# Combine weights spread into two PSUM banks in turn, and the last sums in two banks

## The chip, the cores and the metric

One core of a Trainium2 chip runs the kernel. The metric is device microseconds for one execution, lower is better. The profile names five engines: PE (TensorE: matmuls, with PEld for its weight loads), DVE (VectorE), ACT (ScalarE), POOL (GpSimd) and SP (SyncE, which issues DMAs).

## The reference

The kernel computes two layers over x of shape 8 x 128 x 128. Each layer adds a gated attention over a context and then a gated feed-forward part. The change touches only the end of layer 1: the layer norm of the attention's output, and the mixture of experts that follows.

```python
x = x + tanh(g_xattn[1]) * _ln(out @ Wo, lno_s, lno_b)      # second attention
xf = _layernorm(x)                                           # 1024 rows of 128
scores = softmax(xf @ gate_w.T)                              # 16 experts
# groups of 4 experts: the 2 best groups by the sum of their 2 best scores (+gate_b),
# then the 2 best experts in them; combine = their scores at their places, else 0
h  = silu(xf @ We1 + be1) * (xf @ We3 + be3)                 # 16 experts of 64 columns
y  = einsum('te,ted->td', combine, h @ We2 + be2)
z  = (silu(xf @ ws1 + bs1) * (xf @ ws3 + bs3)) @ ws2 + bs2   # shared experts
x = x + tanh(g_ffn[1]) * (y + z)
```

## The kernel before

The 8 batches are worked in two groups of four; a group is a tile of 128 partitions x 512. Each engine has its own program, written out by hand in the order in which it runs; semaphores (`then_inc`, `wait_ge`) tie the programs together. There is no scheduler: an instruction that waits holds up all that stands behind it on its engine.

The experts' part runs over 18 tiles m, nine for each group g: the first of the nine (n = 0) is the shared experts, the other eight are two experts each. One tile takes these steps:

- PE `moe_up(m)`: three matmuls for `h1` and three for `h3` into the banks 0 to 3 (each product is made of three, lines 476 to 478).
- ACT `silu(m)` (line 1102), then DVE `gated(m)`: `su` = (h3 + bias) * silu (line 1550), and for n > 0 a second multiplication by the combine weights (line 1556, semaphore `g_raw`).
- PE `moe_spread_weights(m)` (line 798) has put these weights into a bank: a matmul with a selector that copies each row's two weights over 64 partitions each. Before, the bank is always 4, so the spread of a tile waits until DVE has read the spread of the tile before (`g_raw`).
- PE `moe_down(m)` (line 809): four products, eight matmul records, added up in bank 6 (group 0) or bank 7 (group 1).

PE runs them in the order up(m), spread(m), down(m - 2). Between the tiles of group 0 the engines work the gate of group 1, which needs the attention's output of group 1. Its chain runs through four engines:

1. DVE `output_spread(1)` (mean and variance, lines 1209 to 1214), POOL a power, DVE `output_scaled(1)` (lines 1466 and 1473), DVE `moe_spread(1)`, POOL a power, DVE `moe_scaled(1)` (line 1224), which makes `xh`.
2. PE `moe_rows(1)` transposes `xh` (line 764), ACT copies it (`x3_hi`), DVE `moe_rows(1)` makes its low part (line 1566), PE `moe_logits(1)` (twelve small matmuls).
3. DVE `gate_start(1)` (lines 1497 and 1498), ACT the exponential (line 1188, which needs another table than silu), DVE `gate_probs`, `gate_pairs`, `gate_groups`, `gate_lower`, `gate_experts` (line 1535 makes `comb`).
4. PE `moe_weights(1)` transposes `comb` (line 778), ACT and DVE copy it in two parts, and only then can `spread(10)` and the second group's gated sums run.

Before the change, attention output of group 1 stays in bank 7 and DVE reads it there, so `moe_down(9)`, the first that adds into bank 7, waits for `o_norm`. At the end DVE adds the sums to x in two instructions of two batches each (line 1647), and SP stores each half (line 342).

Of the kernel before, what the change touches and what calls it, by code (L numbers as in the profile page):

```python
# [4 lines left out]
P = 128  # L5
# [10 lines left out]
STEPS = NG * PAIRS  # L16
# [17 lines left out]
ROWS_1, NULL_1 = 3, 5  # L34
UNITS = {**{k: [("k", k)] for k in range(6)}, **{k: [("v", k - 6)] for k in range(6, 13)},
         13: [("k", 6), ("v", 7)], 14: [("k", 7)]}
UNITS_ACT = (2, 3, 11, 12, 13, 14)


# [10 lines left out]
MISC = misc_order()  # L50
# [10 lines left out]
def gated_layers(nc, x, ctx_in, ctxT_in, wredT_in, cols_in, rows_in, w1_in, w2_in, wqT_in, wkT_in,  # L61
# [6 lines left out]
    with ExitStack() as stack:  # L68
# [227 lines left out]

        def up_bank(u):
            return 3 + (u + 1) % 3 if u < 18 else 4 + 2 * (u % 2)

        def h1_bank(m):  # L300
            return 2 * (m % 2)
# [172 lines left out]
        def _(pe):  # L474
# [306 lines left out]
            def moe_up(m):  # L781
                g, n = divmod(m, 9)
                c = (n + 8) % 9
                if m >= 2:
                    pe.wait_ge(silu_done, m - 1)
                product(bank[h1_bank(m)][:, :], [w[:, c, :] for w in we1s], x3T[g]).then_inc(h1_full, 1)
                if m >= 2:
                    pe.wait_ge(su_done, m - 1)
                product(bank[h3_bank(m)][:, :], [w[:, c, :] for w in we3s], x3T[g]).then_inc(h3_full, 1)

            def moe_spread_weights(m):
                g, n = divmod(m, 9)
                if n:
                    k = 8 * g + n - 1
                    pe.wait_ge(c_ready, g + 1)
                    if k:
                        pe.wait_ge(g_raw, k)
                    pe.matmul(bank[4][:, :], selr[:, (n - 1) * P:n * P], cTs[g][:, :], start=True,
                              stop=True).then_inc(cb_full, 1)

            def moe_down(m):
                g, n = divmod(m, 9)
                if n:
                    pe.wait_ge(g_raw, 8 * g + n)
                else:
                    pe.wait_ge(su_done, m + 1)
                    pe.wait_ge(ld["we2"], 16)
                for b in range(GB):
                    mm = pe.matmul(bank[6 + g][:, b * P:(b + 1) * P], graw[m % 3][:, b * P:(b + 1) * P],  # L809
                                   we2[:, (n + 8) % 9, :], start=(n == b == 0), stop=(n == 8),  # L810
                                   skip_group_check=True)
                mm.then_inc(dn1_done, 1)

            def moe_bias(g):
                pe.wait_ge(misc_read, misc_uses(f"cT_{g}"))
                for b in range(GB):
                    pe.matmul(bank[6 + g][:, b * P:(b + 1) * P], cTf[g][:, b * P:(b + 1) * P], be2[:, :],
                              start=False, stop=False, skip_group_check=True)

            pe.wait_ge(sm_ready, NG)  # L820
# [83 lines left out]
            for m in range(1, 20):  # L904
                if 3 <= m < 18:
                    moe_up(m)
                if m == 1:
                    moe_up(2)
                if m == 10:
                    moe_weights(1)  # L910
                    moe_down(8)
                if m < 18:
                    moe_spread_weights(m)
                if m in (2, 11):
                    pe.wait_ge(*((oT_sb, STEPS) if m == 2 else (o_norm, 2)))
                if m >= 2 and m != 10:
                    moe_down(m - 2)
                if m == 4:
                    moe_rows(1)
                if m == 5:  # L920
                    moe_logits(1)
                if m in (4, 13):
                    moe_bias(m // 13)

        @block.scalar
        def _(act):
# [164 lines left out]
                                       bias=nm[:, s % 2, i:i + 1],  # L1091
                                       accum_out=rs[:, s % 2, i:i + 1]).then_inc(exp_done, 1)

            def output_copy():
                act.wait_ge(o_full, 1)
                copy(z[0], b4(7)).then_inc(o_read, 1)

            def silu(m):
                act.wait_ge(h1_full, m + 1)
# [49 lines left out]
            for k in range(AHEAD, STEPS + 2):  # L1149
                if 1 <= k <= STEPS:  # L1150
                    probabilities(k - 1)
                if k >= 3:
                    attended_out(k - 3)
                if k in UNITS_ACT:
                    for kind, n in UNITS[k]:
                        second_out(kind, n)
                if k == PAIRS + 3:
                    output_copy()
                if k + 1 < STEPS:
                    query_out(k + 1)  # L1160
                if k == ROWS_1:
                    attention_rows(1)
                if k == NULL_1:
                    null_score_copy(1)
                if k == 14:
                    act.wait_ge(misc_full, misc_uses("x3_0"))
                    copy(x3T[0][0], bank[5][:, :]).then_inc(x3_hi, 1)
                if k == 15:
                    act.wait_ge(misc_read, misc_uses("lg_0"))
                    act.activation(ex[:, :, :], sh[:, :, :], ACT.Exp).then_inc(ex_ready, 1)  # L1170
                if k >= 16:
                    silu(k - 16)
                if 4 <= k < 10:
                    m, third = divmod(k - 4, 3)
                    act.wait_ge(ld["moe"], 32)
                    high((we1s, we3s)[m], (we1raw, we3raw)[m], slice(3 * third, 3 * third + 3), (we_hi, 1))
            attended_out(STEPS - 1)
            high_part(0)
            combine_copy(0)
            for m in range(1, 18):  # L1180
                if 2 <= m < 18:
                    silu(m)
                if m == 4:
                    act.wait_ge(misc_full, misc_uses("x3_1"))
                    copy(x3T[1][0], bank[5][:, :]).then_inc(x3_hi, 1)
                if m == 6:
                    act.wait_ge(misc_read, misc_uses("lg_1"))
                    act.activation(ex[:, :, :], sh[:, :, :], ACT.Exp).then_inc(ex_ready, 1)
                if m == 10:
                    high_part(1)  # L1190
                    combine_copy(1)

        @block.vector
        def _(dve):
# [258 lines left out]
                dve.tensor_copy(p0T, bank[5][0:HEADS, :]).then_inc(misc_read, 1)  # L1453

            def output_of(g):
                return (lambda b: b4(7)[:, b, :]) if g else (lambda b: z[0][:, b, :])

            def output_spread(g):
                dve.wait_ge(*((out_done, STEPS) if g else (o_read, 1)))
                spread(output_of(g), 1.0, EPS1)  # L1460

            def output_scaled(g):
# [80 lines left out]
            def gated(m):  # L1543
                g, n = divmod(m, 9)
                dve.wait_ge(silu_done, m + 1)
                dve.wait_ge(h3_full, m + 1)
                if m >= 3:
                    dve.wait_ge(dn1_done, m - 2)

                dve.scalar_tensor_tensor(su[m % 2] if n else graw[m % 3], bank[h3_bank(m)][:, :],  # L1550
                                         col(C_BE3 + (n + 8) % 9), sa[m % 2], op0=ALU.add,
                                         op1=ALU.mult).then_inc(su_done, 1)
                if n:
                    dve.wait_ge(cb_full, 8 * g + n)
                    dve.wait_ge(su_done, m + 1)
                    dve.tensor_tensor(graw[m % 3], su[m % 2], bank[4][:, :], op=ALU.mult).then_inc(g_raw, 1)  # L1556

            def moe_output(g):
                dve.wait_ge(dn1_done, 9 * (g + 1))
# [57 lines left out]
            for m in range(1, 18):  # L1617
                gated(m)
                if m == 1:
                    output_spread(1)  # L1620
                if m == 2:
                    output_scaled(1)
                    moe_spread(1)
                if m == 3:
                    moe_scaled(1)
                if m == 4:
                    moe_rows(1)
                if m == 5:
                    gate_start(1)
                if m == 6:  # L1630
                    gate_probs(1)
                    gate_pairs(1)
                if m == 7:
                    gate_groups(1)
                    gate_lower(1)
                if m == 8:
                    gate_experts(1)
                if m == 9:
                    low_part(1)
                if m == 12:  # L1640
                    moe_output(0)
            dve.wait_ge(dn1_done, 18)
            dve.wait_ge(xb4_ready, NG)
            for half in range(2):
                pair_of = slice(2 * half, 2 * half + 2)
                rows_half = xr[:, GB + 2 * half:GB + 2 * half + 2, :]
                dve.scalar_tensor_tensor(rows_half, b4(7)[:, pair_of, :], tg[:, 3:4], rows_half,
                                         op0=ALU.mult, op1=ALU.add).then_inc(x4_ready, 1)


# [64 lines left out]
```

## Time and profile before

| | |
|---|---|
| median of 3 timed runs | 255.6 us (255.48, 255.6, 256.9) |
| the profiled execution's own time | 256.99 us |
| its span, first to last instruction | 255.2 us |
| PE busy | 229.6 us, 90% of the span |
| DVE busy | 172.1 us, 67% |
| ACT busy | 137.8 us, 54% |
| POOL busy | 76.3 us, 30% |
| mean granted TensorE clock | 0.993 |

The profiled execution has 1.79 us outside its span. The change acts in the last 59 us of the span, from about 196 us on. A busy share is an average; what a step is worth is read from the waits of its own stretch.

### The profile page before, as it was taken

Reading aid. Unit: us, or ns where it says so; the run is one execution under the profiler, and the core shown is the slowest. Engines: PE = TensorE matmul, PEld = TensorE weight load, DVE = VectorE, ACT = ScalarE, POOL = GpSimd, SP = SyncE. Lnnn points to the kernel's source line nnn. Section 1 sums busy time; section 2 is a strip of 40 time slices with the busy share of each in tenths; the row PEclk is TensorE's granted clock in tenths of the full one; section 3 lists DMA queues with packets and bytes.
Section 4 is the critical chain, followed back from the end, with each engine's and each line's share of the span. In section 5 each row is a group of like instructions: output and inputs, shape, how many; then the busy total and the mean of one; then the engine's idle time right before and its main releaser. Section 6 shows DMA issues by size and latency. Waiting matters only on the chain.

```text
span 255.2 us, 4933 instructions
## 1 busy us (share of the span) xinstructions
PE 229.6 (90%) x1718; PEld 185.9 (73%) x1718; DVE 172.1 (67%) x486; ACT 137.8 (54%) x439; POOL 76.3 (30%) x116
## 2 busy tenths in 40 slices
PE   0877999999999989899999998898899869999994
PEld 0454488888998856788878786677778658777884
DVE  2788998436432467775677747886797894786553
ACT  2476764564482667767677766786552212723220
POOL 5133584001300055355555535343450130000000
PEclk9999999999999999999999999999999989999999
DMA  6980000000000500000000000002000000000101
GB/s 214 364 323 1 3 0 1 3 0 0 3 0 3 185 1 4 1 3 0 3 0 4 0 4 0 0 3 94 3 0 1 3 0 0 0 4 0 41 0 44
DMA packets 3084, 8.36 MB, mean 33 GB/s; under 512 B 610, under 2 KB 1012, under 8 KB 3060
## 3 DMA queue, kind: packets, MB, share of 16 engines
q1 hardware_dynamic: 2772, 7.72, 8.3%
q8 instruction: 14, 0.23, 0.4%
q10 hardware_dynamic: 288, 0.33, 0.4%
q14 instruction: 10, 0.08, 0.1%
HBM read 7.52 MB, written 0.52 MB: 32 GB/s over the span
## 4 chain that ended last, share of the span: by engine, by line
PE 61%; DVE 22%; ACT 7%; issue 5%; POOL 2%; DMA 1%; DVEq 0%; POOLq 0%; ACTq 0%
PE bank L649 9%; PE bank L476 8%; PE bank L478 7%; PE bank L477 7%; PE bank L730 4%; PE bank L809 4%; PE bank L703 4%; PE bank L694 4%; PE bank L717 3%; DVE stats L1209 3%; ACT ctx L1090 2%; DVE kT L1556 1%; DVE kT L1550 1%; POOL rstd L363 1%; ACT tiles L928 1%
## 5 line engine op out<-in xcount | busy, mean ns | idle before, releaser
L928 ACT ACTIVATE tiles<-bank 128x512 f32<-128x512 f32 x34 | 20.8, 612 | 25.3 <-PE bank L478 20.9
L1441 DVE COPY turned_raw<-bank 128x512 f32<-128x512 f32 x32 | 22.0, 686 | 17.1 <-PE bank L703 16.9
L363 POOL TENSOR_TENSOR rstd<-ve,mhalf 128x4 f32<-128x4 f32 x12 | 12.2, 1017 | 54.7 <-DVE ve L1214 54.7
L1102 ACT ACTIVATE kT<-bank,cols 128x512 f32<-128x512 f32 x18 | 12.4, 687 | 29.9 <-PE bank L478 29.9
L476 PE MATMUL bank<-turned,ups 128*128 128x512 f32 x60 | 28.1, 468 | 0.0
L1045 ACT ACTIVATE tiles<-bank,cols 128x512 f32<-128x512 f32 x24 | 16.5, 687 | 20.5 <-PE bank L478 20.2
L649 PE MATMUL bank<-w,tiles 128*128 128x128 f32 x192 | 25.5, 277 | 0.0
L649 PEld LDWEIGHTS bank<-w,tiles 128*128 128x128 f32 x192 | 24.3, 191 | 1.7 <-issue 0.2
L478 PE MATMUL bank<-turned,ups 128*128 128x512 f32 x60 | 23.6, 394 | 0.0
L477 PE MATMUL bank<-turned,ups 128*128 128x512 f32 x60 | 23.5, 392 | 0.0
L1090 ACT ACTIVATE tiles<-bank,nm 128x128 f32<-128x128 f32 x64 | 22.4, 378 | 0.1
L1090 ACT ACTIVATE ctx<-bank,nm 128x128 f32<-128x128 f32 x64 | 22.4, 382 | 0.0
L426 POOL TENSOR_TENSOR tiles<-tiles,rr 128x512 f32<-128x512 f32 x16 | 16.3, 1040 | 16.6 <-DVE rr L1435 16.6
L809 PEld LDWEIGHTS bank<-late_raw,kT 128*128 128x128 f32 x144 | 19.3, 199 | 1.1
L1550 DVE SCALAR_TENSOR_TENSOR kT<-bank,cols,kT 128x512 f32<-128x512 f32 x18 | 13.5, 749 | 9.7 <-ACT kT L1102 9.6
L426 POOL TENSOR_TENSOR ctx<-ctx,rr 128x512 f32<-128x512 f32 x16 | 16.3, 1040 | 11.0 <-DVE rr L1435 11.0
L809 PE MATMUL bank<-late_raw,kT 128*128 128x128 f32 x144 | 19.5, 283 | 0.0
L1423 DVE TENSOR_REDUCE nmx<-bank 128x4 f32<-128x512 f32 x16 | 11.0, 687 | 11.6 <-PE bank L694 11.6
L694 PE MATMUL bank<-kT,tiles 64*128 64x128 f32 x256 | 17.8, 279 | 0.4 <-ACT tiles L928 0.4
L694 PEld LDWEIGHTS bank<-kT,tiles 64*128 64x128 f32 x256 | 16.1, 188 | 2.6 <-ACT tiles L928 2.5
L717 PE MATMUL bank<-turned_raw,v 128*64 128x128 f32 x256 | 17.5, 279 | 0.0
L385 POOL TENSOR_TENSOR ups<-ups_raw,ups 128x384 fp32r<-128x384 f32 (+1 forms) x9 | 10.3, 1143 | 22.9 <-ACT ups L928 22.9
(229 smaller groups left out, 532.5 us busy)
## 6 DMA issues: line engine op xcount, KB each, us to landing
ups_raw<-in_we SPq DMA_DIRECT2D x2, 576.0 KB, 4.1
ups_raw<-in_w SPq DMA_DIRECT2D x1, 768.0 KB, 8.9
w<-in_w SPq DMA_DIRECT2D x1, 768.0 KB, 11.4
late_raw<-in_we SPq DMA_DIRECT2D x1, 576.0 KB, 3.6
xr<-in_x SPq DMA_DIRECT2D x2, 256.0 KB, 3.6
ctx<-in_ctx SPq DMA_DIRECT2D x1, 512.0 KB, 5.7
late_raw<-in_wkT SPq DMA_DIRECT2D x1, 512.0 KB, 6.5
ups_raw<-in_wvT SPq DMA_DIRECT2D x1, 512.0 KB, 9.4
```

The costliest lines, as they stand in the source:

```text
L426: pool.tensor_tensor(pr[s % 2][r], pr[s % 2][r], bc(rr[:, s % 2, 4 * r:4 * r + 4], P), op=ALU.mult).then_inc(pn_ready, 1)
L476: pe.matmul(dst, a[0], b[0], start=start, stop=False, skip_group_check=True)
L477: pe.matmul(dst, a[0], b[1], start=False, stop=False, skip_group_check=True)
L478: return pe.matmul(dst, a[1], b[0], start=False, stop=stop, skip_group_check=True)
L649: mm = pe.matmul(bank[6 + g][:, b * P:(b + 1) * P], hraw[u % 4][:, b * P:(b + 1) * P], w2[:, (j + 8) % 12, :], start=(j == b == 0), stop=( ...
L694: mm = pe.matmul(bank[2 * (s % 2) + r][:, batch], qT[s % 2][half, batch], kT[half, hp, batch], start=False, stop=True, skip_group_check=True)
L717: mm = pe.matmul(bank[6][half, batch], v[:, b, hp, half], pT[s % 2][r][:, batch], start=True, stop=True)
L809: mm = pe.matmul(bank[6 + g][:, b * P:(b + 1) * P], graw[m % 3][:, b * P:(b + 1) * P], we2[:, (n + 8) % 9, :], start=(n == b == 0), stop=( ...
L928: return act.activation(dst, src, ACT.Copy, **kw)
L1045: act.activation(hraw[u % 4], bank[up_bank(u)][:, :], ACT.Relu, bias=col(C_B1 + (u % 12 + 8) % 12)).then_inc(h_raw, 1)
L1090: act.activation(pr[s % 2][r][:, b, :], b4(2 * (s % 2) + r)[:, b, :], ACT.Exp, bias=nm[:, s % 2, i:i + 1], accum_out=rs[:, s % 2, i:i + 1] ...
L1441: dve.tensor_copy(pT[s % 2][r], bank[4][:, :]).then_inc(pT_sb, 1)
```

## The change

Five things are changed.

1. The combine weights of the tiles 3, 5 and 7 are spread into bank 7, the other tiles' stay in bank 4. A spread waits for the last reader of its own bank. The tiles 10 to 17 keep bank 4.
2. So that bank 7 is free, ACT copies the attention output of group 1 out of it (`output_copy(1)`, into `z[1]`), between two copies that it makes anyway. DVE's `output_spread(1)` and `output_scaled(1)` read `z[1]`.
3. The gate of group 1 has one step in each tile on DVE: `moe_spread` moves from m = 2 to 3, `moe_scaled` from 3 to 4, `moe_rows` from 4 to 5, `gate_start` from 5 to 6. `gate_probs` and `gate_pairs` stay at 6, the rest too.
4. On PE `moe_rows(1)` moves from the end of m = 4 to m = 5, between up and spread, and `moe_logits(1)` from the end of m = 5 to m = 6, likewise. ACT copies `x3` at m = 5 where it did at 4.
5. Group 1's sums lie in bank 7 for its first two batches and in bank 5 for the others. The last `moe_down` signals after its second batch and again at its end, and DVE's two last instructions wait for one each.

```diff
+CB_BANK = {1: 4, 2: 4, 3: 7, 4: 4, 5: 7, 6: 4, 7: 7, 8: 4, **{m: 4 for m in range(10, 18)}}
...
+        def expert_tiles(m):
+            return 8 * (m // 9) + m % 9
+
+        def moe_rows_of(g, b):
+            return bank[6 if g == 0 else 7 if b < 2 else 5][:, b * P:(b + 1) * P]
...
             def moe_spread_weights(m):
-                    k = 8 * g + n - 1
                     pe.wait_ge(c_ready, g + 1)
-                    if k:
-                        pe.wait_ge(g_raw, k)
-                    pe.matmul(bank[4][:, :], selr[:, (n - 1) * P:n * P], cTs[g][:, :], start=True,
+                    earlier = [t for t in CB_BANK if t < m and CB_BANK[t] == CB_BANK[m]]
+                    if earlier:
+                        pe.wait_ge(g_raw, expert_tiles(earlier[-1]))
+                    if m == 3:
+                        pe.wait_ge(o_read, 2)
+                    pe.matmul(bank[CB_BANK[m]][:, :], selr[:, (n - 1) * P:n * P], cTs[g][:, :], start=True,
...
             def moe_down(m):
-                    mm = pe.matmul(bank[6 + g][:, b * P:(b + 1) * P], graw[m % 3][:, b * P:(b + 1) * P],
-                                   we2[:, (n + 8) % 9, :], start=(n == b == 0), stop=(n == 8),
+                    mm = pe.matmul(moe_rows_of(g, b), graw[m % 3][:, b * P:(b + 1) * P],
+                                   we2[:, (n + 8) % 9, :], start=(n == 0 and b in (0, 2 * g)), stop=(n == 8),
                                    skip_group_check=True)
+                    if m == 17 and b == 1:
+                        mm.then_inc(dn1_done, 1)
...
+                if m == 5:
+                    moe_rows(1)
+                if m == 6:
+                    moe_logits(1)
                 if m == 10:
                     moe_weights(1)
                     moe_down(8)
                 if m < 18:
                     moe_spread_weights(m)
                 if m in (2, 11):
-                    pe.wait_ge(*((oT_sb, STEPS) if m == 2 else (o_norm, 2)))
+                    pe.wait_ge(*((oT_sb, STEPS) if m == 2 else (g_raw, expert_tiles(7))))
+                if m == 11:
+                    pe.wait_ge(misc_read, len(MISC))
                 if m >= 2 and m != 10:
                     moe_down(m - 2)
-                if m == 4:
-                    moe_rows(1)
-                if m == 5:
-                    moe_logits(1)
...
-            def output_copy():
-                act.wait_ge(o_full, 1)
-                copy(z[0], b4(7)).then_inc(o_read, 1)
+            def output_copy(g):
+                act.wait_ge(*((out_done, STEPS) if g else (o_full, 1)))
+                copy(z[g], b4(7)).then_inc(o_read, 1)
...
             attended_out(STEPS - 1)
             high_part(0)
+            output_copy(1)
             combine_copy(0)
...
-                if m == 4:
+                if m == 5:
                     act.wait_ge(misc_full, misc_uses("x3_1"))
                     copy(x3T[1][0], bank[5][:, :]).then_inc(x3_hi, 1)
...
             def output_of(g):
-                return (lambda b: b4(7)[:, b, :]) if g else (lambda b: z[0][:, b, :])
+                return lambda b: z[g][:, b, :]
             def output_spread(g):
-                dve.wait_ge(*((out_done, STEPS) if g else (o_read, 1)))
+                dve.wait_ge(o_read, g + 1)
...
                 if m == 2:
                     output_scaled(1)
+                if m == 3:
                     moe_spread(1)
-                if m == 3:
+                if m == 4:
                     moe_scaled(1)
-                if m == 4:
+                if m == 5:
                     moe_rows(1)
-                if m == 5:
+                if m == 6:
                     gate_start(1)
-                if m == 6:
                     gate_probs(1)
                     gate_pairs(1)
...
-            dve.wait_ge(dn1_done, 18)
             dve.wait_ge(xb4_ready, NG)
             for half in range(2):
+                dve.wait_ge(dn1_done, 18 + half)
...
-                dve.scalar_tensor_tensor(rows_half, b4(7)[:, pair_of, :], tg[:, 3:4], rows_half,
+                dve.scalar_tensor_tensor(rows_half, b4((7, 5)[half])[:, pair_of, :], tg[:, 3:4], rows_half,
```

## Rows read from the trace of the kernel before

**Rows 1.** Timeline of PE, 190 to 256 us: start, us, engine, line, operation [idle before].

```profile
207.87 0.68 PE L798 MATMUL bank<-cTs,selr 128*128 128x512 f32 x1 [2.46 <-DVE kT L1556]
...
214.83 0.26 PE L476 MATMUL bank<-gws,turned 128*128 128x16 f32 x1
...
216.17 0.48 PE L476 MATMUL bank<-turned,ups 128*128 128x512 f32 x1
...
217.63 0.40 PE L798 MATMUL bank<-cTs,selr 128*128 128x512 f32 x1
...
218.68 0.48 PE L476 MATMUL bank<-turned,ups 128*128 128x512 f32 x1
...
249.05 2.84 PE L809 MATMUL bank<-late_raw,kT 128*128 128x128 f32 x24
```

**Rows 2.** Windows of 5 us: busy us by engine, then PEclk, DMA share, GB/s.

```profile
205.00:210.00 5.00, 2.54 (x11) 2.06 (x10) 4.72 (x17) 0.44 (x1) 2.18 (x2) 0.80 0.00 0
210.00:215.00 5.00, 5.00 (x31) 4.22 (x29) 1.75 (x4) 1.29 (x2) 0.10 (x1) 0.86 0.00 0
```

**Rows 3.** Timeline of DVE, 186 to 256 us, the gate's steps and the end.

```profile
198.95 0.69 DVE L1556 TENSOR_TENSOR kT<-kT,bank 128x512 f32<-128x512 f32 x1 [0.42 <-PE bank L798]
199.56 0.88 DVE L1209 BATCH_NORM_STATS2 stats<-bank 128x6 f32<-128x128 f32 x4
...
202.43 1.12 DVE L1466 SCALAR_TENSOR_TENSOR cn<-bank,mv,st 128x128 f32<-128x128 f32 x4
...
206.18 0.75 DVE L1550 SCALAR_TENSOR_TENSOR kT<-bank,cols,kT 128x512 f32<-128x512 f32 x1
...
207.64 1.11 DVE L1224 TENSOR_SCALAR xh<-xr,mv,rstd 128x128 f32<-128x128 f32 x4
208.67 0.74 DVE L1550 SCALAR_TENSOR_TENSOR kT<-bank,cols,kT 128x512 f32<-128x512 f32 x1
...
211.77 0.69 DVE L1566 TENSOR_TENSOR turned<-bank,turned 128x512 fp32r<-128x512 f32 x1 [1.57 <-ACT turned L928]
214.04 0.75 DVE L1550 SCALAR_TENSOR_TENSOR kT<-bank,cols,kT 128x512 f32<-128x512 f32 x1 [1.57 <-ACT kT L1102]
...
216.35 0.22 DVE L1497 TENSOR_REDUCE g<-bank 128x4 f32<-128x64 f32 x1 [0.77 <-PE bank L478]
216.61 0.23 DVE L1498 TENSOR_TENSOR sh<-bank,g 128x64 f32<-128x64 f32 x1
217.89 0.75 DVE L1550 SCALAR_TENSOR_TENSOR kT<-bank,cols,kT 128x512 f32<-128x512 f32 x1 [1.06 <-ACT kT L1102]
...
219.43 0.22 DVE L1502 TENSOR_REDUCE g<-ex 128x4 f32<-128x64 f32 x1
...
221.55 0.75 DVE L1550 SCALAR_TENSOR_TENSOR kT<-bank,cols,kT 128x512 f32<-128x512 f32 x1
...
226.92 0.43 DVE L1487 MAX8 top<-msp 128x8 f32<-128x24 f32 x4
...
228.33 0.23 DVE L1535 SCALAR_TENSOR_TENSOR comb<-msr,pb 128x64 f32<-128x64 f32 x1
...
251.93 0.88 DVE L1647 SCALAR_TENSOR_TENSOR xr<-bank,tg,xr 128x256 f32<-128x256 f32 x2 [1.31 <-PE bank L809]
```

**Rows 4.** Lines by form, DVE, 150 to 256 us: busy us, mean ns of one.

```profile
L1466 DVE SCALAR_TENSOR_TENSOR cn<-cn,mv,st 128x128 f32<-128x128 f32 x4 | 1.1, 343 | 0.0
L1466 DVE SCALAR_TENSOR_TENSOR cn<-bank,mv,st 128x128 f32<-128x128 f32 x4 | 1.1, 344 | 0.0
```

**Rows 5.** Timeline of ACT, 186 to 256 us: one copy, and a table load.

```profile
197.78 0.59 ACT L928 ACTIVATE cTf<-bank 16x512 f32<-16x512 f32 x1 [0.75 <-DVE cTs L1540]
...
219.42 1.28 ACT L1102 ACT_TABLE_LOAD   x1
220.71 0.69 ACT L1102 ACTIVATE kT<-bank,cols 128x512 f32<-128x512 f32 x1
```

**Rows 6.** Timeline of PE, 20 to 40 us: the longest wait without a fall.

```profile
24.48 0.65 PE L597 MATMUL bank<-ident,xh 128*128 128x128 f32 x4 [1.14 <-DVE xh L1224]
```

More of the change, by code:

```diff
@@ L816, in moe_bias @@
                 for b in range(GB):
-                    pe.matmul(bank[6 + g][:, b * P:(b + 1) * P], cTf[g][:, b * P:(b + 1) * P], be2[:, :],
+                    pe.matmul(moe_rows_of(g, b), cTf[g][:, b * P:(b + 1) * P], be2[:, :],
                               start=False, stop=False, skip_group_check=True)
@@ L1157, in _ @@
                 if k == PAIRS + 3:
-                    output_copy()
+                    output_copy(0)
                 if k + 1 < STEPS:
@@ L1555, in gated @@
                     dve.wait_ge(su_done, m + 1)
-                    dve.tensor_tensor(graw[m % 3], su[m % 2], bank[4][:, :], op=ALU.mult).then_inc(g_raw, 1)
+                    dve.tensor_tensor(graw[m % 3], su[m % 2], bank[CB_BANK[m]][:, :], op=ALU.mult).then_inc(g_raw, 1)
             def moe_output(g):
```

## The prediction

> **What bounds the kernel now.** I read the page first: PE is busy 90% of the span, so the question is where the other tenth lies and which of it this change can reach. The change acts behind 196 us only. Without a wait PE takes 1.46 + 1.05 = 2.51 us for a tile (up 216.17 to 217.63, spread and down 217.63 to 218.68), and behind the gate it goes on like that to the end, where the last 24 matmul records follow each other in one piece [rows 1]; nothing in these tiles is changed but the very last. So all depends on when group 1's gate is ready, that is on `comb` (228.33 + 0.23 = 228.56 us [rows 3]): PE waits for it, and everything behind shifts with it.
>
> The timelines of PE and DVE show what sets `comb`. PE waits 2.46 us before the spread of tile 4 [rows 1], because bank 4 is free only when DVE has multiplied tile 3, and DVE has put 2.32 us of output scaling and 1.43 of `moe_spread` before it (202.43 to 206.18, 3.75 together) [rows 3]. Then PE is behind and DVE waits for it: 1.57, 1.57, 0.77 and 1.06 us [rows 3]. The two take turns at waiting. Between the multiplication at 198.95 and `comb` at 228.56, 29.61 us, DVE has this work (starts of one instruction to the next [rows 3]): eight tiles of 0.85 + 0.61 = 1.46 (206.18 to 207.64), of the first only the 0.61 (198.95 to 199.56): 10.83; output spread 1.41 (199.56 to 202.43 less 1.46); output scaling and `moe_spread` 3.75; `moe_scaled` 1.03; `moe_rows` 0.61; `gate_start` 0.49; `gate_probs` and pairs 2.12; groups 2.45 (221.55 to 226.92 less two tiles); experts 1.64. Sum 24.33, so 5.28 us are waits.
>
> A second cost follows the first. The granted clock stood at 0.80 and 0.86 in the two windows after the long wait [rows 2]: it had fallen from the 2.4 to the 1.2 GHz level when PE had been idle 2.46 us, and came back within the second window. What it took is (1 - 0.80) * 5 + (1 - 0.86) * 5 = 1.7 us of PE, and as DVE waits for PE there, 1.7 of the 5.28 us of waits.
>
> **Part by part.** *Banks in turn.* In spreads 3 to 8 no wait for the tile just before is left; spread 2 keeps its own, since tiles 1 and 2 both use bank 4. The added wait of spread 3 (bank 7 copied out) is covered: the copy is done near 198 us and spread 3 comes after 202.
>
> *Output copied by ACT.* One copy of 128 x 512 more, 0.6 us by its neighbour, put where ACT sat idle 0.75 us before its next copy [rows 5]. It delays that copy and the next silu by 0.1 to 0.2 us, and DVE needs that silu at 200.97 only: nothing. If ACT were late by more than 2 us, DVE would pay the excess. What DVE reads now lies in SBUF: the same instruction takes 343 ns from there and 344 from a bank [rows 4], so eight such instructions give nothing. The Trainium skill, VectorE: DVE Perf Modes, section on the TRN2 errata, gives a fixed 58 cycles from SBUF and 120 from PSUM at 0.96 GHz; by that the eight would gain about 0.5 us, an estimate, and the sum below would be 0.5 larger. The rows contradict it for these shapes, and the sum goes by them.
>
> *The gate's steps by tile.* I replay DVE's program with the durations above from 198.95. The first multiplication, output spread, tile 2, scaling, tile 3, `moe_spread`, tile 4, `moe_scaled`: 0.61 + 1.41 + 1.46 + 3.75 + 1.46 + 1.46 + 1.03 = 11.18, no wait among them, ends at 210.13; `xh` is whole 0.08 later (the row lasts 1.11). Before, `moe_scaled` ended at 208.67: this is later by one tile, and it is the price. PE meanwhile: it finished up(4) at 207.87 - 2.46 = 205.41 and needs at most as long now. Spread 4 and down(2) 1.05, the bias matmuls about 1, up(5) 1.46: 208.6 to 208.9. There it stands at `moe_rows(1)` until 210.35 (`xh` and 0.14 from a DVE end to PE's start, as from 206.18 + 0.85 + 0.69 = 207.72 to 207.87 [rows 1, 3]): an idle time of **1.5 to 1.8 us takes the place of the 2.46**. Queued behind it are spread 5, down(3) and up(6).
>
> From there: four transposes 0.44; spread 5 lands about 0.4 later, 211.2, and DVE, which has gone on to `su` of tile 5 and would multiply at 210.98, waits 0.3. Multiply and `moe_rows`: 212.5. PE has put up(6) at 211.84 (after 1.05 for spread and down). `su` of tile 6 follows up(6) by 1.72 (216.17 to 217.89), 213.56: DVE waits 1.1. PE: logits 213.30 to 214.64 (1.34, from 214.83 to 216.17 [rows 1]), spread 6 lands at 215.1; DVE could multiply at 214.4 and waits 0.7. Multiply, `gate_start`: 216.2. The exponential 0.26 and two handovers, 0.35, in which DVE waits, because `gate_start` and `gate_probs` are now next to each other; the table for it is loaded right behind silu(6), from about 213.6 on, 1.28 us, and so in time. Then no more waits: 2.12 + 1.46 + 2.45 + 1.46 + 1.64 = 9.13 more, `comb` at 216.55 + 9.13 = 225.7. Waits 2.4 in place of 5.28: **`comb` 2.9 us earlier**, of which 1.7 is the clock that does not fall and 1.2 the order.
>
> *Bounds.* The banks and the order can't give less than nothing unless the new wait makes the clock fall as well (below); they can't give more than all of DVE's waits, 5.28.
>
> *Group 1's sums in banks 7 and 5.* `moe_down(9)` waits for tile 7's multiplication and for the last reader of bank 5, the copy of the combine weights. That copy starts when DVE's low part is ready, with spread 10; up(11) of 1.46 and spread 11 stand before down(9), so the 0.6 us copy is covered by about 1 us; beyond that, each us late would be a us of PE. *The last sums.* The two instructions take 0.88, 0.40 from start to start of the first [rows 3]. The first can now begin four matmul records before PE's end (0.1 us each, 24 in 2.84 [rows 1]) and is done as PE ends: **0.4 us** off the end. The store of the second half is the last as before.
>
> **Sum.** Against the profiled execution: 256.99 - 2.9 - 0.4 = 253.7. But the timed runs of before lie at 255.48, 255.6 and 256.9, and the profiled one at 256.99: two pairs 1.4 apart, near the 1.7 that a fallen clock costs. I take it that the clock fell in the upper two and not in the lower two. The median, 255.6, then has no 1.7 to win back: 255.6 - 1.2 - 0.4 = **254.0**, close to 253.7 from the other side.
>
> **The rivals.** *A. The clock falls in the usual run of before, and profiling adds the 1.4.* Then the median wins the whole: 255.6 - 3.3 = 252.3. For it: the profiled execution did fall, and the wait is long. Against: profiling does not explain the timed 256.9.
>
> *B. The clock falls in the new kernel.* Place: `moe_rows(1)` at 208.8 to 210.35. It decides by the length of the wait: 2.46 us was followed by a fall, 1.14 (the longest other behind the start) was not [rows 6]; the new 1.5 to 1.8 lies between. Price: 1.7 if all of it meets PE as before, up to 2.4, since behind the wait DVE waits for PE at each of the next steps. 255.7 to 256.4, about 256.0, slower than before.
>
> *C. The table switch is not covered.* If the load for the exponential waited for `gate_start`, DVE would stand 1.28 us more in front of `gate_probs`, with tile 7 behind it: 255.3. Against: the load at 219.42 ran before its silu's input was there (up(7) began at 218.68; in tile 6 `su` came 1.72 behind up, which leaves the silu, 0.69 long, a start about 1.0 behind: 219.7), and the silu started at once when the load was done, 220.71 [rows 1, 3, 5]. The Trainium skill, ScalarE: Activation LUTs, What ACT_TABLE_LOAD costs, counts 1283 ns for the load and 1380 ns more of drain for each switch. By that the switch back to silu would hold tile 7 by about 1.3 us too, and the time would again be near 255.3, an estimate; the trace has the 1283 and no trace of the drain.
>
> *D. The banks do nothing.* With the new order alone, spread 4 would wait for tile 3 about 1.3 us and the rows for the rest: the same `xh`, the same time. So I credit the order, not the banks; without them PE's idle time would be in two pieces.
>
> **Chances.** The forecast 254.0: 0.48; A 0.30; B 0.12; C 0.05; others 0.05. A measurement of this kernel tells about 1% from no change, 2.56 us. Faster by over 1% needs under 253.04: A and the forecast's fast tail, 0.36. Slower by over 1% needs 258.2: a part of the others, 0.05. The same: 0.59. Range: the forecast's own is 253.2 to 254.8 (0.4 for the tail and 0.4 for the waits either way); with A below and C above, 252.0 to 255.7.
>
> **What would show it.** Right: before spread 4 no wait; a PE wait of 1.5 to 1.8 us before line 764's transposes; DVE waits of about 0.3, 1.1, 0.7 and 0.35 between `moe_scaled` and `gate_probs`; `comb` near 225.7 in a span with the clock at 1.00; the first of the last two DVE instructions about 0.4 before PE's end. Wrong: a window of clock 0.5 behind the transposes (B), DVE idle by over 1.5 before line 1502 (C), or a wait of down(9). The forecast fails most simply if timed runs before all had the fall.

## The result and the profile after

The changed kernel takes 254.34 us (median of 14 runs, 253.7 to 255.1). The kernel before, run beside it, takes 257.94 (14 runs, 255.48 to 258.92), not the 255.6 that the first three of these runs gave. The ratio is 0.9875, 95% interval 0.9842 to 0.9908: faster by 1.25%. The forecast of 254.0 is 0.3 off; the outcome that it held likeliest, a time within 1% of before's, is not what came out. Four of the runs reported further down, before's 260.4, 262.5 and 262.6 and the 260.15 of the last halves, lie more than 1.5% above the fastest of their kernel and stand outside the ratios; none of them was profiled.

The new runs lie at two levels, that is, in two close groups with a gap between them. Seven are at 253.7 to 254.0. Six are at 254.7 to 255.0 with a mean clock of 0.992 or 0.993 in their records. The last, 255.1, has a clock of 1.00 and stays unexplained. The median of 14 falls into the gap, where no run lies; that the forecast is 0.3 from it, and not 0.2 or 0.8, is luck. The profiled one is of the upper level: 254.81 us, span 252.9.

First DVE's timeline of the changed kernel, to be held against [rows 3]; DVE's line numbers are 14 higher than before, PE's 7 to 9.

```profile
200.13 0.69 DVE L1570 TENSOR_TENSOR kT<-kT,bank 128x512 f32<-128x512 f32 x1 [0.44 <-PE bank L807]
200.73 0.87 DVE L1223 BATCH_NORM_STATS2 stats<-cn 128x6 f32<-128x128 f32 x4
...
203.59 1.13 DVE L1480 SCALAR_TENSOR_TENSOR cn<-cn,mv,st 128x128 f32<-128x128 f32 x4
...
210.15 1.11 DVE L1238 TENSOR_SCALAR xh<-xr,mv,rstd 128x128 f32<-128x128 f32 x4
...
212.30 0.69 DVE L1570 TENSOR_TENSOR kT<-kT,bank 128x512 f32<-128x512 f32 x1 [0.38 <-PE bank L807]
...
214.64 0.75 DVE L1564 SCALAR_TENSOR_TENSOR kT<-bank,cols,kT 128x512 f32<-128x512 f32 x1 [1.05 <-ACT kT L1115]
216.16 0.69 DVE L1570 TENSOR_TENSOR kT<-kT,bank 128x512 f32<-128x512 f32 x1 [0.77 <-PE bank L807]
...
217.56 0.22 DVE L1516 TENSOR_REDUCE g<-ex 128x4 f32<-128x64 f32 x1 [0.32 <-ACT ex L1202]
...
226.46 0.22 DVE L1549 SCALAR_TENSOR_TENSOR comb<-msr,pb 128x64 f32<-128x64 f32 x1
...
249.68 0.88 DVE L1661 SCALAR_TENSOR_TENSOR xr<-bank,tg,xr 128x256 f32<-128x256 f32 x2 [0.94 <-PE bank L818]
```

From the first multiplication (200.13) to `comb` (226.46 + 0.22 = 226.68) it is 26.55 us where it was 29.61: 3.06 less, of 2.9 forecast. The four waits stand where they were expected, with 0.38, 1.05, 0.77 and 0.32 us. But the first multiplication itself comes 1.18 us later than before's 198.95, and nearly all of that arises ahead of what was changed. PE's timeline and the windows show why.

```profile
183.66 0.94 PE L710 MATMUL bank<-ident,ctx 128*128 128x128 f32 x4 [1.03 <-POOL ctx L433]
184.40 1.91 PE L737 MATMUL bank<-wo,tiles 128*128 128x128 f32 x8
...
211.40 0.63 PE L771 MATMUL bank<-ident,xh 128*128 128x128 f32 x4 [1.37 <-DVE xh L1238]
...
247.18 2.84 PE L818 MATMUL bank<-late_raw,kT 128*128 128x128 f32 x24
```

```profile
180.00:185.00 5.00, 3.97 (x39) 3.71 (x38) 3.83 (x10) 2.83 (x17) 2.20 (x3) 0.89 0.01 3
185.00:190.00 5.00, 5.00 (x36) 4.27 (x35) 3.95 (x24) 3.02 (x6) 1.66 (x2) 0.77 0.00 0
205.00:210.00 5.00, 5.00 (x29) 3.92 (x27) 4.72 (x17) 1.32 (x2) 1.01 (x1) 1.00 0.00 0
210.00:215.00 5.00, 3.63 (x27) 3.33 (x26) 3.57 (x9) 1.75 (x4) 1.28 (x1) 1.00 0.00 0
```

PE's timeline of the kernel before, at the first of these places:

```profile
183.52 0.66 PE L703 MATMUL bank<-ident,ctx 128*128 128x128 f32 x4 [1.03 <-POOL ctx L426]
184.01 1.06 PE L730 MATMUL bank<-wo,tiles 128*128 128x128 f32 x8
```

Behind the new wait of 1.37 us the clock stayed at 1.00, where before it had fallen [rows 2]. It fell in another place, behind a wait of 1.03 us in front of the transposes of the attention's step 16, which both kernels have: eight matmul records took 1.91 us there, 1.06 in before's profile. These transposes start 0.14 us later than before's (183.66, 183.52), the first multiplication 1.18: the other 1.04 us come in between. The end is as forecast. The first of the two last instructions started 249.68 - 247.18 = 2.50 us behind the start of the last 24 records, before it was 251.93 - 249.05 = 2.88 [rows 1, 3]: 0.38 less.

### The profile page after: what moved, and what is told of

The parts are those of the page before. It is cut to its first block, busy times and chain, and to the rows that moved or that the text cites. A ratio compares the mean times of both kernels' runs of the same rounds, so it can differ in the third digit from the quotient of the medians.

```text
span 252.9 us, 4935 instructions
## 1 busy us (share of the span) xinstructions
PE 228.3 (90%) x1718; PEld 186.3 (74%) x1718; DVE 171.6 (68%) x486; ACT 138.3 (55%) x440; POOL 76.3 (30%) x116
## 4 chain that ended last, share of the span: by engine, by line
PE 61%; DVE 21%; ACT 8%; issue 5%; POOL 3%; DMA 1%; DVEq 0%; POOLq 0%; ACTq 0%
PE bank L656 9%; PE bank L483 8%; PE bank L485 7%; PE bank L484 7%; PE bank L737 5%; PE bank L710 4%; PE bank L701 4%; PE bank L818 3%; PE bank L724 3%; DVE stats L1223 3%; ACT ctx L1103 2%; DVE kT L1570 2%; DVE xh L1238 2%; DVE kT L1564 1%; POOL rstd L370 1%
## 5 line engine op out<-in xcount | busy, mean ns | idle before, releaser
L818 PEld LDWEIGHTS bank<-late_raw,kT 128*128 128x128 f32 x144 | 18.4, 191 | 1.1
L818 PE MATMUL bank<-late_raw,kT 128*128 128x128 f32 x144 | 18.6, 275 | 0.0
L737 PE MATMUL bank<-wo,tiles 128*128 128x128 f32 x128 | 17.8, 284 | 0.0
```

The costliest lines, as they stand in the source:

```text
L737: mm = pe.matmul(bank[7][:, batch], oT[s % 2][:, batch], wo[:, hp, :], start=(hp == b == 0), stop=(s == STEPS - 1), skip_group_check=True)
L818: mm = pe.matmul(moe_rows_of(g, b), graw[m % 3][:, b * P:(b + 1) * P], we2[:, (n + 8) % 9, :], start=(n == 0 and b in (0, 2 * g)), stop=(n ...
```

## The experiments

Two numbers are read for each kernel: the times, and in its profile the stretch from DVE's first multiplication to the end of `comb`, called the stretch below. What lies ahead of it and behind it is common to all, but for the last halves, ACT's copy, matmuls that are put in, and falls of the clock.

**One bank.** Every spread goes into bank 4 again; the rest is the changed kernel.

```diff
-CB_BANK = {1: 4, 2: 4, 3: 7, 4: 4, 5: 7, 6: 4, 7: 7, 8: 4, **{m: 4 for m in range(10, 18)}}
+CB_BANK = {m: 4 for m in range(1, 18) if m != 9}
```

> The changed kernel with every spread in bank 4 again (order of the gate, copy by ACT and the last sums stay changed). Theory (the order of the gate's steps brings the gain, the banks nothing): PE's one wait of 1.4 us before the transposes of xh becomes two, about 1.2 us before the spread of tile 4 and about 0.3 before the transposes; comb stays where it is, within 0.3 us, and the time stays at 254.3 within 0.4. Rival (the second bank brings the gain): the spreads wait for DVE again and the time goes back towards before, by 1.5 us or more, to 255.8 or later.

Measured: 253.89 (253.66 to 254.9, 6 runs; before, run beside it, 256.63, ratio 0.9911, 0.9885 to 0.9937). PE's waits in its timeline:

```profile
206.71 0.47 PE L807 MATMUL bank<-cTs,selr 128*128 128x512 f32 x1 [0.96 <-DVE kT L1570]
```

It waits 0.96 us before spread 4, and of the 0.3 expected before the transposes nothing shows. The stretch is 199.34 to 225.90, 26.56, as with two banks. In this order the second bank brings nothing.

**Old order.** The changed kernel with the gate's steps at their old tiles on the three engines.

```diff
-                if m == 5:
-                    moe_rows(1)
-                if m == 6:
-                    moe_logits(1)
...
+                if m == 4:
+                    moe_rows(1)
+                if m == 5:
+                    moe_logits(1)
...
                     output_scaled(1)
-                if m == 3:
                     moe_spread(1)
-                if m == 4:
+                if m == 3:
                     moe_scaled(1)
...
```

> The changed kernel with the gate's steps of group 1 on DVE, PE and ACT back at the tiles where they were before (two banks, copy by ACT and the last sums stay changed). Theory: spread 4 no longer waits, but PE goes on to the transposes of xh and waits there for about 3 us, because xh comes no sooner than before; comb comes about 1.0 us later than in the changed kernel at full clock, and after so long a wait the clock falls in nearly every run, 1.7 us more: 255.3 without and 257.0 with a fall there. Rival (the second bank brings the gain): 254.3, as the changed kernel.

Measured: 258.35 (256.63 to 259.42, 11 runs; ratio to before 1.0056, 1.0022 to 1.0089). No run lies at 255.3: three are at 256.6 to 257.0, eight at 258.1 to 259.4. The long wait is there and the fall behind it:

```profile
209.41 0.63 PE L771 MATMUL bank<-ident,xh 128*128 128x128 f32 x4 [2.73 <-DVE xh L1238]
```

```profile
205.00:210.00 5.00, 2.27 (x17) 1.81 (x15) 4.71 (x17) 0.59 (x1) 1.66 (x2) 1.00 0.00 0
210.00:215.00 5.00, 5.00 (x23) 4.14 (x22) 2.02 (x3) 1.29 (x2) 0.62 (x1) 0.66 0.00 0
```

(1 - 0.66) * 5 = 1.7 us of PE are lost. With this fall in its runs, two banks without the new order give no gain at all; the expectation had the place and the fall right, and the eight upper runs too low by 1.1 to 2.4.

**Last halves alone**, on the kernel before.

```diff
-                    mm = pe.matmul(bank[6 + g][:, b * P:(b + 1) * P], graw[m % 3][:, b * P:(b + 1) * P],
+                    mm = pe.matmul(moe_rows_of(g, b), graw[m % 3][:, b * P:(b + 1) * P],
...
+                    if m == 17 and b == 1:
+                        mm.then_inc(dn1_done, 1)
...
+                dve.wait_ge(dn1_done, 18 + half)
```

> The kernel before with the last sums alone changed: group 1's sums in banks 7 and 5, the last two DVE instructions waiting for one half each. Theory: the first of the two starts about 0.4 us before the end of PE, the second right at it, and the time is 0.4 us less than before in runs with the same clock. Rival (the last store is behind another limit, such as the issue of the store before it): no difference, 0.0 to 0.1.

Measured: 258.34 (255.16 to 260.15, 12 runs; ratio 1.0016, 0.9971 to 1.0061), so the times don't tell: 0.4 us is lost among levels up to 3 us apart. The fastest run is 255.16, before's 255.37. The profiled one was a run without a fall, and it shows two things. The first of the last instructions starts at 250.28, 2.50 behind the start of the last 24 records (247.78): the 0.38 of the changed kernel. And the very wait of 2.46 us that the clock fell behind in before's profile is followed by no fall here:

```profile
199.20 0.69 DVE L1563 TENSOR_TENSOR kT<-kT,bank 128x512 f32<-128x512 f32 x1 [0.42 <-PE bank L801]
...
226.98 0.22 DVE L1542 SCALAR_TENSOR_TENSOR comb<-msr,pb 128x64 f32<-128x64 f32 x1
```

```profile
208.13 0.47 PE L801 MATMUL bank<-cTs,selr 128*128 128x512 f32 x1 [2.46 <-DVE kT L1563]
```

```profile
205.00:210.00 5.00, 2.54 (x17) 1.88 (x17) 4.72 (x17) 0.73 (x2) 1.92 (x2) 1.00 0.00 0
210.00:215.00 5.00, 5.00 (x36) 4.58 (x37) 2.60 (x5) 1.25 (x2) 0.36 (x1) 1.00 0.00 0
```

So the stretch in the old order at full clock is 28.00 us. Before's 29.61 had 1.61 for the fall, and the new order is worth 28.00 - 26.55 = 1.45.

**The long wait filled**, on the kernel before: matmuls that nobody reads, into an idle bank.

```diff
+            def fill(n):
+                for _ in range(n):
+                    pe.matmul(bank[5][:, :], selr[:, 0:P], cTs[0][:, :], start=True, stop=True)
...
+                if m == 4:
+                    pe.wait_ge(misc_read, misc_uses("cT_0"))
+                    fill(9)
                 if m < 18:
                     moe_spread_weights(m)
```

> The kernel before with nine extra 128x512 matmuls into the idle bank 5 in front of the spread of tile 4, whose result nobody reads: PE is busy for 2.07 of the 2.46 us in which it waited, and nothing is delayed. Theory (the long wait itself costs little beyond what DVE sets; the fallen clock behind it costs 1.7): no fall behind the spread of tile 4 in any run, and the median goes down by about 1.5 to 1.7 us against before, while the fastest runs stay at 255.5. Rival (the wait and DVE's order cost the time, the clock is a bystander): same time as before within 0.3 us.

Measured: 255.65 (255.53 to 256.89, 12 runs; ratio 0.9982, 0.9963 to 1.0). The median is 1.0 under before's 256.63, less than expected, and the ratio alone is not clear of no change. The levels say more: none of the twelve runs lies near 257.2 or 258.8, where nine of before's 28 do. Nine more of before's lie at 256.5 to 256.9 and only one of these twelve does; that level belongs to another place, as shown below, and its absence can't be the filling's doing. The stretch is 199.20 to 227.20, 28.00 again: the matmuls put in delay nothing. That more work for PE makes a kernel faster is shown beyond noise only further down, in the old order.

**Both places filled**, on the changed kernel: four such matmuls before step 16's transposes and five before group 1's transposes of `xh`.

```diff
+                if k == 16:
+                    pe.wait_ge(misc_read, misc_uses("lg_0"))
+                    fill(4)
                 if k >= 2:
                     turn_probs(k - 2, 0)
...
                 if m == 5:
+                    pe.wait_ge(misc_read, misc_uses("cT_0"))
+                    fill(5)
                     moe_rows(1)
```

> The changed kernel with matmuls that nobody reads in two of PE's waits: four before the transposes of step 16's first half (wait 1.03 us near 183 us) and five before group 1's transposes of xh (wait 1.4). Theory (the changed kernel's runs lie at 253.8 or, where the clock falls near 184 us, at 254.8): all runs at 253.8 within 0.3, clock 1.00 in every one. Rival (the 1.0 us between the two levels is something else, such as the loads at the start): both levels stay, about half of the runs at 254.8.

Measured: 254.06 (253.64 to 254.26, 6 runs; before 257.79, ratio 0.9851, 0.9803 to 0.9899). None lies at the level of 254.8; two, 254.14 and 254.26, are a little above the 0.3 expected. The stretch is 26.55 once more and begins at 199.10, which is 1.03 before the 200.13 of the run that fell.

**Order alone**, on the kernel before: the DVE, PE and ACT steps in the new tiles, no second bank, no copy, no halves.

```diff
+                if m == 5:
+                    moe_rows(1)
+                if m == 6:
+                    moe_logits(1)
...
                     output_scaled(1)
+                if m == 3:
                     moe_spread(1)
...
```

> The kernel before with the gate's steps of group 1 in the new tiles on DVE, PE and ACT, and nothing else: bank 4 alone, group 1's attention output read from bank 7, the last sums in one bank. Theory (order 1.2 to 1.5 us at full clock, last halves 0.3 to 0.4, banks and copy nothing): fastest runs 254.2, that is 0.4 above the one-bank kernel and 1.3 under before's fastest; no fall behind tile 4, because PE's wait there is 1.0 and not 2.5 us, so the median is 254.2 to 255.2. Rival (the copy by ACT carries part of the gain): fastest runs 254.7 or later.

Measured: 254.45 (254.03 to 255.75, 6 runs; ratio 0.9874, 0.9828 to 0.992). Its stretch is 199.32 to 225.89, 26.57:

```profile
199.32 0.69 DVE L1556 TENSOR_TENSOR kT<-kT,bank 128x512 f32<-128x512 f32 x1 [0.44 <-PE bank L798]
...
225.66 0.23 DVE L1535 SCALAR_TENSOR_TENSOR comb<-msr,pb 128x64 f32<-128x64 f32 x1
```

The fastest run is 0.37 above the one-bank kernel's 253.66; the last halves account for it, and nothing is left for the copy. The order alone gives the ratio of the whole change, though it lacks the last halves' 0.4: only one of its six runs fell near 184, and six of the changed kernel's 14.

**Old order, its wait filled**: the old-order kernel with `fill(10)` before the transposes of `xh`.

```diff
                 if m == 4:
+                    pe.wait_ge(misc_read, misc_uses("cT_0"))
+                    fill(10)
                     moe_rows(1)
```

> The kernel with two banks and the old order of the gate, with ten matmuls that nobody reads in PE's wait of 2.7 us before the transposes of xh. Theory (that kernel was slow because its one long wait was followed by a fall nearly every time): its levels of 256.8 and 258.4 go down to about 255.0, by 1.7 us or more, which leaves about 1.2 us to the order itself at full clock. Rival (the old order with two banks is itself slow, for the path through ACT and DVE): no more than 0.5 us less than without the extra matmuls.

Measured: 255.26 (255.01 to 255.88, 9 runs; ratio 0.9907, 0.9871 to 0.9943), 3.1 less than unfilled: all nine runs lie below 256, where all eleven lay above 256.6. Here more work for PE makes the same kernel faster beyond doubt. The stretch is 199.55 to 227.42, 27.87. Against 26.55 the order is worth 1.32 with two banks; the banks and the copy in the old order are worth 28.00 - 27.87 = 0.13.

**Spread and down first**: one more change of order on PE, on the changed kernel.

```diff
-                if m == 5:
-                    moe_rows(1)
-                if m == 6:
-                    moe_logits(1)
...
                     moe_spread_weights(m)
+                if m == 6:
+                    moe_logits(1)
...
                     moe_down(m - 2)
+                if m == 5:
+                    moe_rows(1)
```

> The changed kernel with one more change of order on PE: in tile 5 the transposes of xh behind spread 5 and down(3) instead of before them, in tile 6 the logits behind spread 6. Theory (what is left of DVE's waits, 0.4, 1.05, 0.8 and 0.3 us, comes from spread 5, down(3) and spread 6 standing behind the waiting transposes and the logits): spread and down go into PE's wait, DVE's waits fall to under 1 us together, comb comes 1.0 to 1.7 us sooner and the time is 252.2 to 252.9 at full clock. Rival (DVE is bound by its own work there): 253.8, no gain over the changed kernel.

Measured: 252.09 (252.0 to 253.05, 6 runs; ratio to before 0.9782, 0.9738 to 0.9826). It beats both kernels, by a little more than expected. DVE's timeline in the tiles 5 and 6, with the ends of the stretch, and PE's transposes of `xh`:

```profile
200.23 0.69 DVE L1570 TENSOR_TENSOR kT<-kT,bank 128x512 f32<-128x512 f32 x1 [0.44 <-PE bank L807]
...
211.28 0.74 DVE L1564 SCALAR_TENSOR_TENSOR kT<-bank,cols,kT 128x512 f32<-128x512 f32 x1
212.12 0.69 DVE L1570 TENSOR_TENSOR kT<-kT,bank 128x512 f32<-128x512 f32 x1
212.80 0.69 DVE L1580 TENSOR_TENSOR turned<-bank,turned 128x512 fp32r<-128x512 f32 x1
213.62 0.75 DVE L1564 SCALAR_TENSOR_TENSOR kT<-bank,cols,kT 128x512 f32<-128x512 f32 x1
214.47 0.69 DVE L1570 TENSOR_TENSOR kT<-kT,bank 128x512 f32<-128x512 f32 x1
215.09 0.22 DVE L1511 TENSOR_REDUCE g<-bank 128x4 f32<-128x64 f32 x1
215.90 0.22 DVE L1516 TENSOR_REDUCE g<-ex 128x4 f32<-128x64 f32 x1 [0.32 <-ACT ex L1202]
...
224.80 0.22 DVE L1549 SCALAR_TENSOR_TENSOR comb<-msr,pb 128x64 f32<-128x64 f32 x1
```

```profile
211.50 0.63 PE L771 MATMUL bank<-ident,xh 128*128 128x128 f32 x4 [0.26 <-DVE xh L1238]
```

Of the four waits only the one for the exponential is left, and the stretch (200.23 to 225.02) is 24.79, 1.76 less. DVE's other waits in the changed kernel came from PE, which stood 1.37 us before the transposes with ready work queued behind them; here it waits 0.26 there.

**The same, filled near 183**: with the four matmuls before step 16's transposes as above.

> The kernel with spread and down before the transposes of xh, and four matmuls that nobody reads in PE's wait near 183 us. Theory (its runs lie at 252.05, or 1.0 higher where the clock falls near 184): all runs at 252.05 within 0.3, none near 253. Rival (the upper level has another cause): some runs near 253 as before.

Measured: 252.11 (252.0 to 252.17, 6 runs; before 257.18, ratio 0.9803, 0.9761 to 0.9846). All six lie within 0.17 us and none at 253.05, where one of six lay before; that alone would be too few to tell.

**Before, filled near 183 alone**, its long wait left as it is.

> The kernel before with four matmuls that nobody reads in PE's wait near 183 us, and its wait of 2.46 us in front of spread 4 left as it is. Theory (before's runs lie at 255.5 without a fall, 256.6 with one near 184, 257.2 with one behind spread 4, and 258.8 where the clock stays low behind spread 4 for twice as long): 256.6 vanishes, 255.5, 257.2 and 258.8 remain. Rival (258.8 is the sum of a fall near 184 and one behind spread 4): 258.8 vanishes as well, nothing above 257.4.

Measured: 255.74 (255.52 to 258.8, 12 runs; ratio 0.9972, 0.9932 to 1.0012). Eight runs at 255.5 to 255.8, two at 257.35, two near 258.8, none at 256.6, where before had five of 23. The rival is out: 258.8 is not the sum of two falls in two places. With the two kernels above, none of 24 runs filled near 183 lies at the level of a fall there.

**Before, unchanged**, for another profile.

> The kernel before, unchanged, for another profile of it. Theory: the upper levels of its times are falls of the clock that its windows show: 257.2 with 1.7 us of PE lost behind spread 4, 258.8 with about 3.3 lost, 256.6 with 1.7 lost near 184. Rival: a time of 257 or more at a granted clock of 1.00 throughout.

Measured: 256.39 (255.73 to 258.95, 8 runs; ratio 0.9977, 0.9931 to 1.0023). The profiled run took 258.77, and it has the windows of that level, which no profile had shown:

```profile
208.16 0.47 PE L798 MATMUL bank<-cTs,selr 128*128 128x512 f32 x1 [2.46 <-DVE kT L1556]
```

```profile
205.00:210.00 5.00, 2.54 (x14) 2.05 (x13) 4.69 (x18) 0.69 (x1) 1.88 (x2) 0.88 0.00 0
210.00:215.00 5.00, 5.00 (x18) 4.06 (x17) 1.20 (x2) 1.06 (x2) 0.39 (x1) 0.50 0.00 0
215.00:220.00 5.00, 5.00 (x33) 4.46 (x33) 2.17 (x5) 1.24 (x3) 0.00 (x0) 0.94 0.00 0
```

0.6 + 2.5 + 0.3 = 3.4 us of PE lost, twice the 1.7 of [rows 2], all behind the same wait of 2.46 us. Its stretch is 199.24 to 230.38, 31.14: 3.14 more than at full clock. So before's levels are 255.5 with no fall, 257.2 with a fall behind spread 4, 258.8 with one that lasts twice as long, and 256.6 with one near 184. The last was not profiled in this kernel: it rests on the changed kernel's profile and on the filling there, which left none of 12 runs at it.

**Spread and down first, one bank.** The best order with every spread in bank 4.

> The kernel with spread and down before the transposes of xh, with every spread in bank 4 again. Theory (DVE's own work sets the pace there; a spread that waits costs only if PE has no time to spare): PE waits about 0.9 us before spread 4, and as spread 5 and down(3) now stand before the transposes, these may start up to 0.3 us later; 252.1 to 252.5 at full clock. Rival (once the order is right, the second bank is what lets PE run ahead): 252.9 or later, back to half of the gain over the changed kernel.

Measured: 253.62 (253.11 to 254.78, 6 runs; before 257.28, ratio 0.9861, 0.981 to 0.9911). Three runs lie at 253.1 to 253.2, and three with a clock of 0.993 at 254.05 to 254.8. At full clock that is 0.6 above the expected range, and the rival holds.

```profile
206.68 0.47 PE L807 MATMUL bank<-cTs,selr 128*128 128x512 f32 x1 [0.97 <-DVE kT L1570]
...
211.67 0.60 PE L771 MATMUL bank<-ident,xh 128*128 128x128 f32 x4
```

```profile
210.81 0.75 DVE L1564 SCALAR_TENSOR_TENSOR kT<-bank,cols,kT 128x512 f32<-128x512 f32 x1 [0.36 <-ACT kT L1115]
...
212.94 0.69 DVE L1580 TENSOR_TENSOR turned<-bank,turned 128x512 fp32r<-128x512 f32 x1 [0.58 <-ACT turned L941]
```

Spread 4 waits 0.97 us as in the one-bank kernel, up(5), spread 5 and down(3) stand behind it, and the transposes, now last, start 12.36 us behind the first multiplication (199.31), where with two banks they start 11.27 behind it: DVE waits 0.36 and 0.58 that the two banks had spared it, and the stretch is 25.85, 1.06 more than with them. The banks are worth 0 in the changed kernel and 1.1 us in the better order.

## Why the prediction was right in the time and wrong in the comparison

- **The order of the gate's steps** was to bring 1.2 us: 1.45 by profiles at full clock (28.00 to 26.55), 1.32 with two banks on both sides. The replay of DVE's program was right in each wait: 0.3, 1.1, 0.7, 0.35 forecast, 0.38, 1.05, 0.77, 0.32 measured. Of the 0.27 by which 1.45 is more than the replay's 1.18, 0.09 lies in before, where the fall had cost 1.61 of the path and not 1.7, and 0.18 in the changed kernel, whose stretch is 26.55 and not 26.73 (225.68 - 198.95): DVE's work between its waits took a little less than the sum of the rows of before.
- **The wait that takes the place of the 2.46** was to be 1.5 to 1.8 us: 1.37, a little shorter, in the place named.
- **The last halves**, 0.4: 0.38 to 0.39 in the profiles. **The copy** nothing: the order alone is short of the one-bank kernel by the halves only. DVE's eight reads from SBUF took what they took from the bank (1.13 against 1.12 for four, 0.87 against 0.88 for the other four [rows 3]). The Trainium skill, VectorE: DVE Perf Modes, section on the TRN2 errata, would have had 0.5 us there by its fixed cycles, an estimate; for these shapes the rows show none of it.
- **The banks** nothing (rival D): so it is in this order of PE (26.56 with one bank, 26.55 with two). PE's wait stayed in one piece, 0.96 before spread 4, not in two. In the order with spread and down first the banks are worth 1.1 us, as the last experiment shows.
- **The table switch** (rival C) was covered:

```profile
214.59 1.28 ACT L1202 ACT_TABLE_LOAD   x1
217.27 0.26 ACT L1202 ACTIVATE ex<-sh 128x64 f32<-128x64 f32 x1 [1.40 <-DVE sh L1512]
217.55 1.28 ACT L1115 ACT_TABLE_LOAD   x1
218.84 0.69 ACT L1115 ACTIVATE kT<-bank,cols 128x512 f32<-128x512 f32 x1
```

  In ACT's timeline of the changed kernel the load for the exponential was done 1.40 us before the exponential, which waited for `gate_start`, began, and the silu followed its own load at once. The Trainium skill, ScalarE: Activation LUTs, What ACT_TABLE_LOAD costs, adds a drain of 1380 ns to each switch; nothing of that kind lies between 217.55 + 1.28 and 218.84.
- **The step that failed** is the reading of three times: "The median, 255.6, then has no 1.7 to win back". Two of those three had no fall, as I took it, but of 14 runs most have one, and the median is 257.94. Of the 257.94 - 254.34 = 3.6 us, order and halves are 1.7 at full clock (255.5 to 253.8); the other 1.9, the larger part, is that before's runs have more and longer falls. That part is not steady: before's medians in the later measurements are 256.39 to 257.79. Rival A had the size, 3.3, at 0.30. Its first half, that the clock falls in before's usual run, was right; that profiling adds 1.4, and so its time of 252.3, was wrong. Between the two filled kernels, 255.65 on before and 254.06 on the changed one (not run beside each other), it is 1.6.
- **Not seen at all** was the fall near 184 us, 1.03 us of the path, at the level of six of the changed kernel's 14 runs. The kernel before has it too (its level of 256.6). I had gone by before's one profile and taken the places without a fall in it as safe.
- **Rival B** took the length of a wait for what decides. It doesn't: 2.46 us went without a fall in the profile of the last halves and was followed by one of two lengths in the two profiles of before, and 1.03 was followed by one in the changed kernel. What does decide was not tried, and stays open. The runs don't even show that a longer wait is followed by a fall more often. Behind 2.73 us, in the old-order kernel, none of 11 runs lay at its level without a fall (255.0 when filled); but the 1.37 us of the changed kernel shows no fall in its profile and no level of its own, and of before's 28 runs beside the first experiments nine lie at the two levels of the 2.46 us wait and nine at the level put down to the 1.03. Nor is the wait all: with the last halves alone the program is the same as before's until past that wait, and seven of 12 runs lay at 258.3 or more, where five of before's 28 did. Counts of falls in a few runs compare kernels badly.

## What to carry to other kernels

Replay the in-order program of the engine that has the most work in the stretch, with the starts of the profile: here it gave four waits to 0.1 us. When an engine is made to wait, look what ready work stands behind the wait: moving spread and down in front of it gave another 1.7 us, as much as the whole change at full clock, and only then did the second bank pay. And before a few per cent are forecast from a median of three, see whether the runs lie at levels; if the clock can fall behind a wait, count the levels of before first.

## What the runs showed of the hardware

- The fall of TensorE's clock costs this kernel three prices: 1.0 us near 184 (first multiplication at 200.13 and at 199.10), 1.6 behind spread 4 (stretch 29.61 and 28.00), and 3.1 there when it lasts twice as long (31.14; PE losing 3.4 instead of 1.7). The times of one and the same program, before, lie at each of these levels and at the one without a fall.
- Matmuls that nobody reads, put into a wait, remove the levels of the fall behind it: ten of them took the old-order kernel from 258.35 to 255.26, with no run of either in the other's range; nine left none of 12 runs at before's levels of 257.2 and 258.8, and four near 183 none of 24 at the level of a fall there.
